# A graph network kernel: key distances measured by ScalarE, and a message stage unrolled with double buffers

### What is the reference?

```python
h = relu(layernorm(x));  x = x + gat3(h, src, dst, edge_attr)      # three GATv2 layers, 2 heads
h = relu(layernorm(x));  x = x + gcn(h, src, dst, weight, bias)    # with self loops
h = relu(layernorm(x));  x = x + spmm3(h, src, dst, edge_weight)   # (h + hops 1 to 3) / 4
h = relu(layernorm(x));  x = x + dictionary_gcn(h, W[8], W_dict)   # 8 gated feature maps
# gcn:  deg = segment_sum(1, row);  norm = deg[row]**-0.5 * deg[col]**-0.5
#       out = segment_sum(norm * (h @ weight)[row], col) + bias
```

### What does the change do?

In the rank stage, VectorE's shift by 9 goes. ScalarE takes the absolute value of key/512 minus (partition + 511/1024) instead, and GpSimd compares that with 0.5. In the message stage all loops are unrolled, each hand-over between engines lies one step later than the work that it takes over (a chunk passes through ten steps), the small buffers and PSUM tiles become pairs, the transposes read `K.hd` directly, and the scan writes `K.u` directly, so that the copies into `hc` and `K.u` go.

```diff
 def ranks(nc, K, a):
...
         def _(act):
+            act.wait_ge(s.s_mid, 1)
+            act.wait_ge(K.s_keys0, 32)
             for c in peeled(act, K.NCH):
...
                     for k in KEYS:
+                        if again(c) or t > 1:
+                            act.wait_ge(s.by_name[f"down_{k}"], n - 1)
+                        nc.scalar.activation(away[k, t % 2][:], keyb[k][0:K.NP, bass.ds(n * P, P)], ACT.Abs,
+                                             bias=mid[:], scale=1.0 / LO).then_inc(s.by_name[f"part_{k}"], 1)
                     for k in KEYS:
                         act.wait_ge(s.by_name[f"counted_{k}"], n + 1)
...
             def onehot(c, t, k):
-                nc.vector.tensor_scalar(pbi[k, b][:], keyb[k][0:K.NP, bass.ds(n * P, P)], 9, None,
-                                        ALU.arith_shift_right).then_inc(s.by_name[f"part_{k}"], 1)
...
-                        nc.gpsimd.tensor_scalar(ohpt[k, b][:], pbi[k, b][:], K.part[0:K.NP, :], None,
-                                                ALU.is_equal).then_inc(s.by_name[f"down_{k}"], 1)
+                        nc.gpsimd.tensor_scalar(ohpt[k, b][:], away[k, b][:], 0.5, None,
+                                                ALU.is_lt).then_inc(s.by_name[f"down_{k}"], 1)
...
 def gcn_messages(nc, K):
+    ADD, SCALE, RELU, TM, SCAN, UT, ROW_, STORE = 2, 3, 4, 5, 6, 7, 8, 9
+    steps = range(K.NCH + STORE + 1)
+    due = lambda n, lag: 0 <= n - lag < K.NCH
...
         @block.scalar
-                    nc.scalar.copy(hc[:].rearrange("p t e -> p (t e)"), K.hd[:, bass.ds(at, CH)]).then_inc(s.s_hc, 1)
-                    nc.scalar.copy(urow[:], ps_u[:])
-                    nc.scalar.copy(K.u[:, bass.ds(at, CH)], us[:, 1:CH + 1])
-                    nc.scalar.drain().then_inc(s.s_row, 1)
+            for n in steps:
+                if due(n, SCALE):       # Sqrt, 4 stores of x
+                if due(n, TM):          # 4 stores of h
+                if due(n, STORE):       # 2 stores of urow
+                if due(n, RELU):        # 12 scalings
+                if due(n, ROW_):
+                    nc.scalar.copy(urow[b][:], ps_u[b][:]).then_inc(s.s_row, 1)
...
         @block.vector
+            for n in steps:
+                if due(n, SCAN):
+                    v.wait_ge(s.s_tm, c + 1)
+                    nc.vector.tensor_tensor_scan(K.u[:, col(c)], K.nstart[:, col(c)],
+                                                 ps_m[b][:].rearrange("p t e -> p (t e)"),
+                                                 K.u[:, c * CH - 1:c * CH] if c else 0.0,
+                                                 ALU.mult, ALU.add).then_inc(s.s_sum, 1)
+                if due(n, ADD):         # adds of x, statistics
+                if due(n, SCALE):       # 1/sd, scales and shifts
```

More of the change, by code:

```diff
@@ L189, in ranks @@
 def ranks(nc, K, a):
-    with phase(nc, "rank", ["s_cast", "s_tp", "s_zero"]
+    with phase(nc, "rank", ["s_cast", "s_tp", "s_zero", "s_mid"]
                + [f"{n}_{k}" for n in ("part", "down", "along", "copied", "looked", "counted", "dotted") for k in KEYS]
@@ L198, in ranks @@
         colc = {k: s.sb(f"colc_{k}", [P, K.NT]) for k in KEYS}
-        pbi = {(k, b): s.sb(f"pbi_{k}{b}", [K.NP, P], I32) for k in KEYS for b in (0, 1)}
+        mid = s.sb("mid", [K.NP, 1])
+        away = {(k, b): s.sb(f"away_{k}{b}", [K.NP, P]) for k in KEYS for b in (0, 1)}
         ohp = {(k, b): s.sb(f"ohp_{k}{b}", [P, K.NP], BF16) for k in KEYS for b in (0, 1)}
@@ L238, in _ @@
         def _(act):
+            act.wait_ge(s.s_mid, 1)
+            act.wait_ge(K.s_keys0, 32)
             for c in peeled(act, K.NCH):
+                if again(c):
+                    act.wait_ge(K.s_keys1, 32)
                 for t in range(T):
                     n = c * T + t
+                    for k in KEYS:
+                        if again(c) or t > 1:
+                            act.wait_ge(s.by_name[f"down_{k}"], n - 1)
+                        nc.scalar.activation(away[k, t % 2][:], keyb[k][0:K.NP, bass.ds(n * P, P)], ACT.Abs,
+                                             bias=mid[:], scale=1.0 / LO).then_inc(s.by_name[f"part_{k}"], 1)
                     for k in KEYS:
@@ L254, in _ @@
             nc.vector.memset(zb[:], 0.0).then_inc(s.s_zero, 1)
+            nc.vector.tensor_scalar(mid[:], K.part[0:K.NP, :], -1.0, -(LO - 1) / (2.0 * LO), ALU.mult,
+                                    ALU.add).then_inc(s.s_mid, 1)
             v.wait_ge(K.s_rows, 48)
@@ L276, in onehot @@
                 n, b = c * T + t, t % 2
-                if again(c) or t > 1:
-                    v.wait_ge(s.by_name[f"down_{k}"], n - 1)
-                nc.vector.tensor_scalar(pbi[k, b][:], keyb[k][0:K.NP, bass.ds(n * P, P)], 9, None,
-                                        ALU.arith_shift_right).then_inc(s.by_name[f"part_{k}"], 1)
                 v.wait_ge(s.by_name[f"counted_{k}"], c * T + max(t, 1))
@@ L864, in gcn_messages @@
 def gcn_messages(nc, K):
-    names = ["s_hc", "s_dt", "s_x1", "s_sd", "s_sc", "s_h", "s_tm", "s_sum", "s_tr", "s_row",
-             "s_st"]
-    with phase(nc, "msg", names, ["rec", "ld", "gat", "stx", "sv"]) as (block, s):
+    names = ["s_dt", "s_x1", "s_sd", "s_sc", "s_h", "s_tm", "s_sum", "s_tr", "s_row"]
+    ADD, SCALE, RELU, TM, SCAN, UT, ROW_, STORE = 2, 3, 4, 5, 6, 7, 8, 9
+    steps = range(K.NCH + STORE + 1)
+    due = lambda n, lag: 0 <= n - lag < K.NCH
+    with phase(nc, "msg", names, ["rec", "ld", "gat", "stx", "sv", "st"]) as (block, s):
         rec = [s.sb(f"rec{u}", [P, T, REC]) for u in range(SLOTS)]
@@ L873, in gcn_messages @@
         L = ln_bufs(s, 2 * T)
-        sc, sh = s.sb("sc", [P, 3 * T]), s.sb("sh", [P, 3 * T])
-        hc = s.sb("hc", [D, T, P])
+        sc, sh = ([s.sb(f"{k}{b}", [P, 3 * T]) for b in (0, 1)] for k in ("sc", "sh"))
         h = [s.sb(f"h{u}", [P, 3 * T, D]) for u in range(SLOTS)]
-        us = s.sb("us", [D, CH + 1])
-        urow = s.sb("urow", [P, T, D])
-        ps_d, ps_m, ps_u = s.ps("d", [P, T, D]), s.ps("m", [D, T, P]), s.ps("u", [P, T, D])
+        urow = [s.sb(f"urow{b}", [P, T, D]) for b in (0, 1)]
@@ L882, in _ @@
+        ps_d, ps_u = ([s.ps(f"{k}{b}", [P, T, D]) for b in (0, 1)] for k in ("d", "u"))
+        ps_m = [s.ps(f"m{b}", [D, T, P]) for b in (0, 1)]
+        col = lambda c, t=0, n=CH: slice(c * CH + t * P, c * CH + t * P + n)
         @block.sync
         def _(sp):
[L884 to L902, removed]
@@ L904, in _ @@
-            chunk_steps(sp, K, 0, body)
+            for c in range(K.NCH):
+                w, at = c % SLOTS, c * CH
+                if c >= SLOTS:
+                    sp.wait_ge(s.s_h, c - SLOTS + 1)
+                    hold(sp, s)
+                    sp.wait_ge(s.s_sc, c - SLOTS + 1)
+                    hold(sp, s)
+                    sp.wait_ge(s.stx[w], 2 * MOVED * turn(c, w))
+                    hold(sp, s)
+                    sp.wait_ge(s.gat[w], turn(c, w) * (16 * T))
+                    hold(sp, s)
+                sp.dma_start(rec[w][0:LOW], rows_of(K.recd, at)[0:LOW]).then_inc(s.rec[w], 16)
+                sp.dma_start(rec[w][LOW:P], rows_of(K.recd, at)[LOW:P]).then_inc(s.rec[w], 16)
+                sp.dma_start(x[w][0:LOW, 0:T, :], rows_of(K.xs, at)[0:LOW]).then_inc(s.ld[w], 16)
+                sp.dma_start(x[w][LOW:P, 0:T, :], rows_of(K.xs, at)[LOW:P]).then_inc(s.ld[w], 16)
+                sp.dma_start(x[w][0:LOW, T:2 * T, :], rows_of(K.xd, at)[0:LOW]).then_inc(s.ld[w], 16)
+                sp.dma_start(x[w][LOW:P, T:2 * T, :], rows_of(K.xd, at)[LOW:P]).then_inc(s.ld[w], 16)
@@ L906, in _ @@
         @block.gpsimd
         def _(gp):
[L908 to L920, removed]
@@ L922, in _ @@
-            chunk_steps(gp, K, 0, body)
+            for c in range(K.NCH):
+                w = c % SLOTS
+                gp.wait_ge(s.rec[w], turn(c, w) * MOVED + MOVED)
+                if c >= SLOTS:
+                    gp.wait_ge(s.s_x1, c - SLOTS + 1)
+                hold(gp, s)
+                for t in range(T):
+                    nc.gpsimd.indirect_dma_start(
+                        g[w][:, t, :], None, K.tab[2][:, :],
+                        bass.IndirectOffsetOnAxis(ap=rec[w][:].bitcast(I32)[:, t, R_RHO:R_RHO + 1], axis=0)
+                    ).then_inc(s.gat[w], 16)
@@ L924, in _ @@
         @block.tensor
         def _(pe):
[L926 to L930, removed]
+            for n in steps:
+                if due(n, TM):
+                    c, w, b = n - TM, (n - TM) % SLOTS, (n - TM) % 2
                     pe.wait_ge(s.s_h, c + 1)
-                    pe.wait_ge(s.s_sum, c)
+                    if c > 1:
+                        pe.wait_ge(s.s_sum, c - 1)
                     for t in range(T):
-                        last = nc.tensor.transpose(ps_m[:, t, :], h[w][:, t, :], K.ident[0:P, 0:P])
+                        last = nc.tensor.transpose(ps_m[b][:, t, :], h[w][:, t, :], K.ident[0:P, 0:P])
@@ L935, in body @@
```

(122 more changed lines are left out.)

### What did one profiled run look like?

How to read it: one execution, slowest core, us unless ns; L and a number is a source line. 1 busy time by engine, 2 the same in 40 slices (tenths; PEclk the granted TensorE clock), 3 DMA queues, 4 the chain that set the end, 5 groups by cost and what they waited for, 6 DMA issues and landing times. The chain is left out here.

```text
span 5088.2 us, 59834 instructions
## 1 busy us (share of the span) xinstructions
PE 3124.1 (61%) x11843; PEld 1741.6 (34%) x11843; DVE 3347.6 (66%) x11190; ACT 2199.2 (43%) x5088; POOL 2253.5 (44%) x1913
## 2 busy tenths in 40 slices
PE   4777887775674785852215433332232299999998
PEld 1224444453343442431114422222222233333333
DVE  6996666664776785874455543346444388888888
ACT  2336888873553342424532200003333255555554
POOL 2447766615662533414305487778888600000000
PEclk9998999986776896975556655555555599999999
DMA  2003444433332221217639833343333222222221
GB/s 111 0 7 86 120 113 116 116 106 77 87 88 50 52 56 36 59 35 176 167 89 227 192 85 74 74 85 79 79 80 82 77 73 80 77 76 83 77 77 64
DMA packets 663015, 443.55 MB, mean 87 GB/s; under 512 B 280210, under 2 KB 589695, under 8 KB 662403
## 3 DMA queue, kind: packets, MB, share of 16 engines
q1 hardware_dynamic: 388376, 261.22, 18.2%
q0 software_dynamic: 128000, 96.21, 10.1%
q10 hardware_dynamic: 146381, 83.38, 5.8%
HBM read 233.67 MB, written 210.61 MB: 87 GB/s over the span
## 5 line engine op out<-in xcount | busy, mean ns | idle before, releaser
L1993 PE MATMUL last_ps_z<-k_w,last_at 128*128 128x512 f32 x1568 | 746.6, 609 | 0.0
L2087 DVE SCALAR_TENSOR_TENSOR last_res<-last_zc,last_gate,last_res 128x128 f32<-128x128 f32 (+1 forms) x1960 | 558.5, 347 | 42.2 <-issue 1.7
L620 POOL DMA_INDIRECT gat_g<-gat_out,gat_rec x200 | 245.7, 1228 | 399.0 <-DMA gat_rec<-records_d 307.1
L1993 PEld LDWEIGHTS last_ps_z<-k_w,last_at 128*128 128x128 f32 x1568 | 275.3, 190 | 320.1 <-issue 320.1
L620 POOL DMA_INDIRECT gat_g<-in_x,gat_rec x200 | 254.0, 1270 | 226.6 <-DMA gat_rec<-records_d 132.7
L2048 ACT ACTIVATE last_zc<-last_ps_z 128x768 f32<-128x768 f32 x392 | 319.8, 816 | 60.9 <-PE last_ps_z L1993 42.9
L1256 POOL DMA_INDIRECT hop_g<-hop,hop_rec x200 | 252.5, 1262 | 91.3 <-issue 57.9
L1381 POOL DMA_INDIRECT gate_g<-hops_sum,gate_rec x200 | 244.7, 1224 | 76.4 <-issue 59.8
L1369 POOL DMA_INDIRECT node_rows<-gate_row,gate_rec x200 | 251.4, 1257 | 61.0 <-issue 60.4
L1573 POOL DMA_INDIRECT first_recinf<-node_info,first_recidx x200 | 242.3, 1212 | 77.0 <-issue 60.7
L1403 PE MATMUL gate_ps_m<-k_ident,gate_msg 125*128 125x125 f32 x100 | 27.4, 429 | 385.1 <-DVEq L1497 385.1
(11 more groups left out here) (335 smaller groups left out, 8954.1 us busy)
## 6 DMA issues: line engine op xcount, KB each, us to landing
node_rows<-first_row SPq DMA_DIRECT2D x97, 528.0 KB
last_row<-node_rows SPq DMA_DIRECT2D x97, 528.0 KB
first_x<-in_x SPq DMA_DIRECT2D x97, 256.0 KB
out<-last_res SPq DMA_DIRECT2D x97, 256.0 KB
gat_out<-gat_orow SPq DMA_DIRECT2D x75, 224.0 KB
hop<-hop_orow ACTq DMA_DIRECT2D x50, 224.0 KB
gat_rec<-records_d SPq DMA_DIRECT2D x75, 84.0 KB
k_keyb_src<-in_src ACTq DMA_DIRECT2D x1, 6000.0 KB, 19.7
```

The source lines that it names most:

```text
L620: nc.gpsimd.indirect_dma_start(g[w][:, k * T + t, :], None, src[:, :], bass.IndirectOffsetOnAxis(ap=rec[w][:].bitcast(I32)[:, t, word:word ...
L1993: return nc.tensor.matmul(ps_z[b][0:q, hs, :], at_[c % 2][:, t, 0:q], K.w3[:, hs, :], start=start, stop=not start)
L2087: nc.vector.scalar_tensor_tensor(out=res[w][0:q, t, :], in0=zc[c % 2][0:q, t, k, :], scalar=gate[c % 3][0:q, t, k:k + 1], in1=before, op0= ...
```

### What were the times without the change?

| what | value |
|---|---|
| median of 3 runs | 5094.68 us (5093.02 to 5100.4) |
| profiled execution, time and span | 5089.87 us, 5088.2 us |
| busy, whole span | PE 61%, VectorE (DVE) 66%, ScalarE (ACT) 43%, GpSimd (POOL) 44% |
| rank stage, key shifts on VectorE | first at 56.9 us, last at 363.3 us |
| 130 to 500 us: busy | VectorE 306.8, PE 276.0, GpSimd 208.7, ScalarE 169.5 of 370 us |
| message stage, gathers | first at 2292.9 us, last at 2561.8 us |
| message stage, scans | first at 2316.2 us, last at 2614.4 us |
| 2380 to 2500 us: busy | ScalarE 60.7, VectorE 58.0, GpSimd 49.5, PE 30.5 of 120 us; DMA engines 70% |

### What did the forecast say?

The prediction took VectorE to bound the rank stage and ScalarE with its DMA issues the message stage. It summed 5094.7 - 22 - 30 to about 5043 us, 8 times in 10 between 5018 and 5073 us.

### Faster or slower?

The edit saved 1.5% of the run time.

The kernel after takes 5016.16 us (median of 4 runs, 5011.68 to 5026.82) against 5093.85 us before (4 runs, 5087.97 to 5100.4): a ratio of 0.985, 95% interval 0.983 to 0.987. The forecast was 5043 us, with a range from 5018 us.

A forecast was written before the change was run, and what follows sets the result against it.

The forecast's parts named there:

- 22 us from the rank stage: Rank stage: 26 us freed on VectorE over 100 tiles if the rest keeps up, counted as 22 us saved.
- 30 us net from the message stage: Message stage: 40 us saved over 25 chunks, less a longer pipeline fill, fewer steps of load lead and slower DMA issues.
- VectorE's instructions follow each other with no wait: Rank stage: VectorE bounds it, with no idle time put down to a wait mid-stage, at 3.08 us a tile.
- The shifts' term: Rank stage: removing both key shifts from VectorE frees 0.26 us a tile, 26 us for 100 tiles.
- The fear that the chain over ScalarE and GpSimd would get longer: Rank stage: chain through lookup matmul lengthens, about covered by two buffers; if every tile waits 0.6 us, 34 us net lost.
- ScalarE's copies and store issues stand one after the other: Message stage: ScalarE with DMA issues bounds it, 12.5 us a chunk: scalings 4.7, ten issues about 5, three copies 1.8.
- two copies of 0.61 us each off that chain: Message stage: two of ScalarE's three copies per chunk go, saving 0.61 us each.
- the rest of its 1.6 us a chunk: Message stage: copies, a drain and about 0.2 us waiting for scales save some 1.6 us a chunk, 40 us in all.
- the estimate was 6 us for start and end: Message stage: the deeper pipeline starts and ends later, an estimated loss of 6 us.
- not to 80%: Message stage: DMA engines, 70% busy before, go to about 80%, which lengthens issues.

### Why was the prediction right in its direction, too small in the rank stage, and wrong about the message stage's cause?

The forecast was 22 us from the rank stage and 30 us net from the message stage, 5043 us in all, between 5018 and 5073 us. The traces show 42.6 us and 27.7 us, and the medians 77.7 us in all (5093.85 to 5016.16 us). The remaining 7 us are not assigned: the stages behind, which the change does not touch, differed by up to 14 us between single executions.

**Main cause, rank stage (42.6 us).** The step that failed is that VectorE's instructions follow each other with no wait, so that only the shifts' room, 0.26 us a tile, could be won. The shifts' term came out as counted: with the two shifts kept on VectorE as dead work the stage took 285.6 us instead of 263.3 us, 22.3 us. (An ordinary tile gave 0.29 us, 2.88 against 2.59 us, and the first tile of a chunk 0.21 us less than that, so a part of the match is luck.) But the kernel before needed 305.9 us. Of the other 20 us, 17 were a wait that three tiles of four do not have: at the first tile of each chunk VectorE asks for the count matmul of the tile just before, not of two tiles before. That tile took 3.64 us instead of 2.91 us. With that wait alone relaxed in the kernel before, on VectorE and on GpSimd, all tiles took 2.91 or 2.92 us and the stage 289.1 us, 16.8 us less.

The change leaves the wait's text as it was, and makes the wait short. Before, GpSimd's mask (its comparison) hung on VectorE's shift of the same tile, the lookup matmul on the mask, and the count matmul behind it came so late that VectorE, at the next chunk, ran into it: at one border it started 0.83 us after VectorE had begun the tile, and after the change 0.06 us. ScalarE makes the distances ahead of VectorE, and the mask takes 0.53 us instead of 0.88 us for src. Which of the two counts more no run separates; in an ordinary tile of the kernel after a mask ended 1.3 us before its lookup began (189.86 and 191.19 us), so the early start alone would do there. The lookup matmul's idle time for 65 tiles falls from 43.4 us to 15.0 us, and a first tile takes 2.80 us where the others take 2.59 us.

The warning was in the numbers of before: 65 tiles in 200 us are 3.08 us a tile, and a tile in the timeline was 2.91 us. The difference, 0.17 us times 100 tiles, is 17 us, which is what the wait measured. The forecast read VectorE as having no idle time put down to a wait, from the row of a shift; the one-hot rows do have some. The view of waits nearly hid it: in those 200 us it books 3.2 us, in 16 waits, on the one-hot row of dst and 0.3 us, in 2, on that of src, while the rest of the slow tiles shows only as longer steps from one instruction to the next. The fear that the chain over ScalarE and GpSimd would get longer was wrong: it starts earlier, and its work is shorter for src (0.40 us for the distances and 0.53 us for the mask, against 0.22 and 0.88 us).

The last 3 to 4 us of the rank stage's gain fit the one-hot row of dst, which takes 0.24 us behind the shift kept as dead work and 0.29 us in the kernel before, where GpSimd's mask runs at that moment; no run isolates it. The Trainium skill (SBUF — State Buffer, section "SBUF: two separate sides") says that VectorE and GpSimd share a pair of ports as an exclusive lock for some kinds of VectorE instruction. In the kernel before, the same comparison mostly took 0.96 us for src, beside the bf16 one-hot rows, and 0.60 us for dst, beside an instruction that reads PSUM, which is in line with that but does not show such a lock.

**Main cause, message stage (27.7 us).** The size was right and the mechanism wrong. The step that failed is that ScalarE's copies and store issues stand one after the other: the forecast took two copies of 0.61 us each off that chain, and the drain that goes with them stood only in the rest of its 1.6 us a chunk. With two such copies put back into the kernel after, the stage took 340.7 us against 346.5 and 343.0 us in two runs without them: they cost nothing that can be measured, since stores are issued while the copies run. What the kernel before lost time to was its drain behind the copies, an instruction that waits for the engine's earlier work: it kept the first store issue until both copies had ended, 1.19 us after the first copy began, against 0.10 us after the change. With that drain alone removed from the kernel before, loops and hand-overs as they were, the stage fell from 374.2 to 349.1 us and the kernel from 5090.39 to 5063.07 us. With it put back into the kernel after (and the copies with it), the stage rose from 340.7 to 363.3 us. The unrolling, the one-step hand-overs, the second buffers and the dropped copies are left with 3 to 6 us (349.1 against 346.5 and 343.0 us), hardly more than the 4 us between executions. That the size came out near was luck: what the drain exposed was the copy of the sums, which stays, and one of the two copies that go; the other one ran beside an issue already.

The Trainium skill (Perfetto Trace Analysis, section "DVE / Act Engine Instruction") has the sequencer ready for the next instruction once it has pushed one into the wait queue, before that one executes. The store issued 0.10 us after the start of a copy of 0.59 us agrees with it.

Smaller terms: the deeper pipeline starts later by 13.4 us (first load to first scan 39.8 us against 26.4 us; the estimate was 6 us for start and end). It ends faster, as the last four chunks took 34.3 us (2506.19 to 2540.51) against 45.6 us (2568.80 to 2614.36). The unrolled loops shorten the gaps between issues (a median of 0.15 us inside the old loop, 0.03 us ahead of it and in the kernel after). What that is worth is not shown: the kernel before took 12.30 us a chunk ahead of its loop and 12.86 us in it, but the kernel after, which has no loop, also went from 11.08 to 11.32 us over the same chunks, and the issues in the old loop were shorter (0.49 us on average against 0.57 us ahead of it). The DMA engines went to 74% (2335 to 2455 us), not to 80%.

### What carries over to other kernels?

Compare the mean time of a step over a long stretch with one step of the timeline: if they differ, look for the step that is slow, here the first of each chunk, before counting what an instruction costs. On an engine that also issues DMAs, look whether something makes the issues wait for the end of the instruction in front of them, since only then did it cost its time; a drain did, and a completion signalled by the copy itself did not. When work moves to an engine that can run ahead, look also at who is released earlier by it, since that may be worth as much as the room.

### What was not expected of the hardware?

ScalarE's queue issues DMAs beside the engine's own copies: a chunk with three copies of 0.6 us and ten issues took no longer than one with a single copy (11.01 us a chunk, third to twenty-first scan, with the two dead copies; 11.24 and 11.06 us in two runs without them). GpSimd's comparison of 98 x 125 integers mostly took 0.96 us for src and 0.60 us for dst in the same kernel; what ran beside it on VectorE differed, and no run shows that this is the reason.
